# Selective scan with a ternary layer: preparation spread to one large VectorE operation a slot

### What does this kernel compute?

```python
proj = x @ x_proj_w.T + x_proj_b
dt_r, Bm, C = split(proj, [64, 80])
dt = softplus(dt_r @ dt_proj_w.T + dt_proj_b)
dA = exp(einsum('bld,dn->bldn', dt, -exp(A_log)))
dBX = (dt * x)[..., None] * Bm[:, :, None, :]
h[l] = dA[l] * h[l - 1] + dBX[l]              # the scan along l
s = einsum('bldn,bln->bld', h, C)
x = layernorm(x + s)
w = ternary(ffn_weight) * alpha               # -1, 0, 1 by 0.7 * mean |w|
out = layernorm(x + x @ w.T + ffn_bias)
```

### Which lines change?

The steps of `prep` and `post` get other slots. The softplus chain of VectorE (relu_plus, less_rounded, plus_log, u_of) goes from slots 2, 3, 3, 4 and 5, 6, 6, 8 to 1, 2, 3, 4 and 6, 7, 8, 9; statistics go from slots 5, 9, 12, 15 to 5, 10, 12, 16 (slot 0 of the next chunk). The steps of the other engines and the transfers are moved with them.

```diff
-STATS = {5: (0, 0), 9: (0, 1), 12: (1, 0), 15: (1, 1)}
+STATS = {5: (0, 0), 10: (0, 1), 12: (1, 0), UPC: (1, 1)}
...
# SyncE: c_save from slot 1 to 0, store(i-2, 1) from 2 to 3, u_save(nxt, 1) from 11 to 12, u_load(nxt, 1) from 13 to 14
...
# GpSimd prep
-                if s in (4, 7):
-                    first_products(c, (s - 4) // 3)
+                if s in (4, 9):
+                    first_products(c, (s - 4) // 5)
...
# ScalarE prep
-                if (s, place) == (0, 1):
+                if (s, place) == (-1, 1):
                     act.wait_ge(S["proj_ps"], c.times(1, 2))
...
-                if (s, place) == (1, 1):
+                if (s, place) == (0, 1):
                     exp_of(c, 0)
+                if (s, place) == (1, 0):
+                    one_more(c, 0)
                 if (s, place) == (2, 0):
-                    one_more(c, 0)
+                    log_of(c, 0)
                     b_part1(c)
-                if (s, place) == (2, 1):
-                    log_of(c, 0)
...
                 if (s, place) == (5, 0):
                     u_part1(c, 0)
-                    one_more(c, 1)
                     first_exps(c, 0)
                 if (s, place) == (5, 1):
-                    log_of(c, 1)
+                    one_more(c, 1)
                 if (s, place) == (6, 0):
                     u_part2(c, 0)
                 if (s, place) == (7, 0):
+                    log_of(c, 1)
                     u_part3(c, 0)
# ... u_part1 to 3 of half 1 from slots 9, 10, 11 to 10, 11, 12
# ScalarE post: rstd_of(c, 0, 1), normalise(c, 1), xn_transposed(c, 1), rstd_of(c, 1, 1), normalise_out(c, 1) a slot later
...
# VectorE prep
-                    if step == ((2, 0), (5, 0))[q]:
+                    if step == ((1, 0), (6, 0))[q]:
                         relu_plus(c, q)
-                    if step == ((3, 0), (6, 0))[q]:
+                    if step == ((2, 0), (7, 0))[q]:
                         less_rounded(c, q)
-                    if step == ((3, 1), (6, 1))[q]:
+                    if step == ((3, 0), (8, 0))[q]:
                         plus_log(c, q)
-                    if step == ((4, 0), (8, 0))[q]:
+                    if step == ((4, 0), (9, 0))[q]:
                         u_of(c, q)
...
-                for k, q, s0 in ((0, 0, 6), (0, 1, 10), (1, 0, 13), (1, 1, UPC)):
+                for k, q, s0 in ((0, 0, 6), (0, 1, 11), (1, 0, 13), (1, 1, UPC + 1)):
...
# TensorE prep
+                if step == (-2, 1):
+                    project(c, 0)
                 if step == (-1, 0):
-                    project(c, 0)
+                    project(c, 1)
                 if step == (0, 0):
-                    project(c, 1)
-                if step == (1, 0):
                     z_of(c, 0)
...
# ... u_transposed(c, 1) and take_part(c, 1, .) from slots 8, 9, 10 to 9, 10, 11
# TensorE post: xn_of(c, 1) and ffn(c, 1, .) from slots 12, 13, 14 to 13, 14, 15
```

More of the change, by code:

```diff
@@ L262, in slot @@
                 prev = i + -1
+                if s == 0 and nxt.exists():
+                    c_save(nxt)
                 if s == 1 and i.exists():
                     c_load(i, 1, 1, unit(prev, 15) + 1 if prev.exists() else None)
[L265 to L268, removed]
                 if s == 3 and i.exists():
                     c_load(i, 1, 2, unit(i, 1) + 1 if prev.exists() else None)
+                if s == 3 and (i + -2).exists():
+                    store(i + -2, 1)
                 if s == 5 and nxt.exists():
@@ L287, in slot @@
                     c_load(nxt, 0, 2, unit(i, 9) + 1)
+                if s == 12 and nxt.exists():
                     u_save(nxt, 1)
@@ L290, in slot @@
                     c_load(nxt, 0, 3, unit(i, 11) + 1)
+                if s == 14 and nxt.exists():
                     u_load(nxt, 1)
@@ L518, in prep @@
                 if (s, place) == (7, 0):
+                    log_of(c, 1)
                     u_part3(c, 0)
-                if (s, place) == (9, 0):
+                if (s, place) == (10, 0):
                     u_part1(c, 1)
-                if (s, place) == (10, 0):
+                if (s, place) == (11, 0):
                     u_part2(c, 1)
-                if (s, place) == (11, 0):
+                    first_exps(c, 1)
+                if (s, place) == (12, 0):
                     u_part3(c, 1)
-                    first_exps(c, 1)
             def copy_y(c, h, ts, last):
@@ L585, in post @@
                     xn_transposed(c, 0)
-                if (s, place) == (9, 1):
+                if (s, place) == (10, 1):
                     rstd_of(c, 0, 1)
-                if (s, place) == (10, 1):
+                if (s, place) == (11, 1):
                     normalise(c, 1)
                 if (s, place) == (12, 1):
-                    xn_transposed(c, 1)
                     rstd_of(c, 1, 0)
                 if (s, place) == (13, 1):
+                    xn_transposed(c, 1)
                     normalise_out(c, 0)
-                if (s, place) == (15, 1):
+                if (s, place) == (UPC, 1):
                     rstd_of(c, 1, 1)
-                if (s, place) == (16, 1):
+                if (s, place) == (UPC + 1, 1):
                     normalise_out(c, 1)
@@ L632, in _ @@
                                      bias=proj_bias[:]).then_inc(S["proj_ok"], 1)
-            for s in range(1, UPC):
+            for s in range(UPC):
                 for place in range(2):
@@ L642, in _ @@
                 decays(first, 0, k)
+            prep(first + 1, -1, 1)
             for i in range(NCH + 2):
@@ L953, in prep @@
                     take_part(c, 0, 1)
-                if step == (8, 1):
+                if step == (9, 1):
                     u_transposed(c, 1)
-                if step == (9, 1):
+                if step == (10, 1):
                     take_part(c, 1, 0)
-                if step == (10, 1):
+                if step == (11, 1):
                     take_part(c, 1, 1)
@@ L996, in post @@
                     ffn(c, 0, 1)
-                if step == (12, 0):
+                if step == (13, 0):
                     xn_of(c, 1)
-                if step == (13, 0):
+                if step == (14, 0):
                     ffn(c, 1, 0)
-                if step == (14, 0):
+                if step == (15, 0):
                     ffn(c, 1, 1)
@@ L1037, in _ @@
             fill(first, 0)
-            project(first + 1, 0)
+            prep(first + 1, -2, 1)
+            prep(first + 1, -1, 0)
             for i in range(NCH):
```

### What did one profiled run look like?

The page is one execution under the profiler, slowest core; times in us unless marked ns, Lnnn a source line. Parts: engine busy times, 40 slices in busy tenths (PEclk is TensorE's granted clock), DMA queues, the critical chain, the costliest instruction groups (busy, mean ns, idle before and its releaser), DMA issues.

```text
span 819.6 us, 19489 instructions
## 1 busy us (share of the span) xinstructions
PE 692.5 (84%) x7206; PEld 608.3 (74%) x7206; DVE 731.9 (89%) x775; ACT 593.7 (72%) x1173; POOL 682.4 (83%) x571
## 2 busy tenths in 40 slices
PE   4258979899897989989797989989798998979885
PEld 2137768788787878878687878878787887878773
DVE  4238999999999999999999999999999999999991
ACT  3536677877877787788777787787778788777533
POOL 2027999899998989899898989999898989899980
PEclk9978999999999999999999999999999999999996
DMA  2795959798796969889695979869596888869200
GB/s 82 104 224 147 172 152 205 176 195 204 135 192 173 183 177 195 191 164 223 142 191 163 178 185 198 212 135 208 153 194 172 196 188 186 201 133 198 78 26 26
DMA packets 189043, 136.47 MB, mean 167 GB/s; under 512 B 84946, under 2 KB 168724, under 8 KB 188948
## 3 DMA queue, kind: packets, MB, share of 16 engines
q1 hardware_dynamic: 187986, 134.42, 75.3%
q10 hardware_dynamic: 962, 0.80, 0.3%
HBM read 111.59 MB, written 23.59 MB: 165 GB/s over the span
## 4 chain that ended last, share of the span: by engine, by line
POOL 73%; issue 22%; PE 2%; POOLq 1%; ACT 1%; DMA 1%; SPq 0%; DVE 0%; ACTq 0%; DVEq 0%
POOL states L392 63%; POOL past L360 6%; POOL a_first L375 2%; POOL carry L365 1%; PE misc L986 1%; DMA dtw<-in_dt_b 1%; PE misc L1027 0%; POOLq L359 0%; POOLq L134 0%; SPq L310 0%; PE y L874 0%; PE misc L912 0%; POOLq L391 0%; PE misc L972 0%; ACT e_t L566 0%
## 5 line engine op out<-in xcount | busy, mean ns | idle before, releaser
L392 POOL TENSOR_TENSOR states<-states,c_all 128x1024 f32<-128x1024 f32 x256 | 604.9, 2365 | 21.0 <-DVE states L679 2.2
L679 DVE TENSOR_TENSOR_SCAN states<-decay,dbx 128x1024 f32<-128x1024 f32 x256 | 583.4, 2280 | 32.4 <-PE dbx L846 16.3
L417 ACT ACTIVATE decay<-dtt,a_neg 128x508 f32<-128x508 f32 x512 | 332.4, 711 | 0.0
L846 PE MATMUL dbx<-b_diag,u_stack 128*128 128x64 bf16 x4096 | 273.5, 247 | 36.7 <-DMA u_stack<-u_scr 21.2
L846 PEld LDWEIGHTS dbx<-b_diag,u_stack 128*128 128x128 bf16 x4096 | 247.8, 122 | 55.6 <-DMA u_stack<-u_scr 23.0
L874 PE MATMUL y<-ident,states 128*128 128x128 f32 x2048 | 270.9, 276 | 8.5 <-POOL states L392 5.4
L874 PEld LDWEIGHTS y<-ident,states 128*128 128x128 f32 x2048 | 235.6, 143 | 35.6 <-POOL states L392 13.7
L360 POOL TENSOR_TENSOR past<-a_first,states 128x8 f32<-128x8 f32 x192 | 53.3, 278 | 73.5 <-DVE states L679 71.9
L986 PE MATMUL misc<-w_ffn,e_t 128*128 128x256 f32 x256 | 74.1, 413 | 0.0
L544 ACT ACTIVATE rstd<-stats,eps_col 128x2 f32<-128x2 f32 x64 | 18.7, 292 | 56.9 <-DVE stats L743 56.9
L455 ACT ACTIVATE u_parts<-misc 128x512 bf16<-128x512 f32 x32 | 19.1, 596 | 51.1 <-PE misc L921 51.1
(11 more groups left out here) (71 smaller groups left out, 535.3 us busy)
## 6 DMA issues: line engine op xcount, KB each, us to landing
c_all<-c_scr SPq DMA_DIRECT2D x128, 512.0 KB, 7.2
u_stack<-u_scr SPq DMA_DIRECT2D x256, 128.0 KB, 6.2
u_scr<-u_parts SPq DMA_DIRECT2D x32, 384.0 KB, 5.4
out_y<-xs SPq DMA_DIRECT2D x32, 256.0 KB, 7.1
xt<-in_x_t SPq DMA_DIRECT2D x14, 512.0 KB, 7.1
b_diag<-b_scr SPq DMA_DIRECT2D x256, 8.0 KB
b_scr<-b_parts SPq DMA_DIRECT2D x16, 128.0 KB, 2.2
xt<-in_x_t SPq DMA_DIRECT2D x2, 256.0 KB, 4.3
```

Source lines behind the costliest of these rows:

```text
L392: nc.gpsimd.tensor_tensor(h[:], h[:], c_all[:, g // H, ls], ALU.mult).then_inc(S["prod_ok"], 1)
L417: nc.scalar.activation(decay[g][:, :, j, 1:LS], dtt[c.par][:, h, :].rearrange("p (s l) -> p s l", l=LS)[:, :, 1:LS], ACT.Exp, scale=a_neg[ ...
L679: nc.vector.tensor_tensor_scan(out=states[r][:].rearrange("p g l -> p (g l)"), data0=decay[g][:, ls].rearrange("p g l -> p (g l)"), data1= ...
L846: last = nc.tensor.matmul(dbx[r][:, b, :, k * BL:(k + 1) * BL].rearrange("p g l -> p l g"), u_stack[c.par][:, blk, h * P:(h + 1) * P], b_d ...
```

### How fast was the old version?

| what | before |
|---|---|
| time, median of 3 | 827.71 us |
| profiled execution: time, span | 821.46 us, 819.6 us |
| VectorE (DVE) busy | 731.9 us, 89% |
| GpSimd (POOL) busy | 682.4 us, 83% |
| TensorE (PE) busy | 692.5 us, 84% |
| ScalarE (ACT) busy | 593.7 us, 72% |
| scans, DVE, 256 | 583.4 us, 2280 ns each |

### Faster or slower?

The kernel now needs 4.4% more time.

The changed kernel takes 863.22 us (median of 4 runs, 861.37 to 864.45) against 828.37 us for the kernel before in the same comparison: ratio 1.0437, 95% interval 1.0407 to 1.0467. It is 35 us slower. The profiled execution took 862.76 us with a span of 861.0 us (before 821.46 and 819.6 us). The profiled execution of before was faster than those timed here (825.28 to 829.35 us), so the two traces differ by 41 us where the medians differ by 35.

The account below looks back on a forecast made before the run. VectorE was taken to set the pace, busy 89% of the span inside a chunk. Added waiting before slot 8 (7.4 us), a nearly paid extra operation and 2 us off for evener slots gave 833 us, range 816 to 843.

Parts of the forecast that it names:

- The stretch before slot 8: From slot 4's ut product to slot 8's scan: ScalarE's w_t moves behind a wait, so 11.27 us against 10.74 us.
- What that wait was worth: Later start of slot 8's scan: 0.53 us more a chunk, 7.4 us over fourteen chunks.
- Where I expect as much waiting as before: Slots 14 and 15: TensorE's two projections move next to the two ffn products, with no added waiting expected.
- 2 us for evener slots: Whole kernel: 2 us taken off the forecast time because VectorE's slots become evener.
- the extra operation "nearly paid": Outside the stretch: one more large VectorE operation, about 0.4 us, nearly paid by parting slot 3's pair, about 0.35 us.
- The other side: Before slot 8: ScalarE keeps its 0.70 us wait, 9.97 us replace 10.74 us, about 817 us; faster by over 0.5%: 0.3.

### Why was the prediction wrong?

The forecast was 833 us, slower by under 1%, range 816 to 843; the time is 863.22 us. The direction held, the size did not. The main cause is that two engines that feed VectorE came late: VectorE's wait for TensorE's fills of dbx grew from 16.2 to 40.1 us, and its wait for ScalarE's decays from 8.9 to 22.9 us. The forecast had the second and put the first at nothing.

**The stretch before slot 8: right.** The forecast said that on ScalarE the w_t operation moves behind the wait for GpSimd's a_first while the logarithm stays in the gapless stretch, so that from the ut product of slot 4 to the scan of slot 8 it takes 11.27 us instead of 10.74. The trace after shows 11.27 us, with a wait for the decays of 1.66 us instead of 0.70.

**What that wait was worth: right in most chunks, with a term missing.** The forecast priced the stretch at 0.53 us in each of 14 chunks, 7.4 us, and the median over the chunks is 0.53 us. What was not in the sum: in two chunks TensorE was granted 0.50 of its clock (1.2 GHz) for about 5 us after this stretch, late fills and a held-up product followed, and these chunks took 52.1 and 52.2 us instead of about 49, about 6 us together. With w_t put ahead of the wait and the logarithm behind the decays, the changed kernel took 843.04 instead of 863.22 us, and from the third chunk on none is longer than 48.7 us. These 20 us are more than the stretch had cost, as this order is better than that of before: the stretch then takes 10.23 us, 0.5 us less than before the change. The Trainium skill (TensorE: Matmul & The Clock Gate, "What's actually happening") says that the clock follows how busy the engine has been. The trace agrees in part: PE was busy for 4.75 of the 7 us around one fall, but each of these 14 chunks has such a stretch, and the clock fell in only seven of them (in chunk 2, with PE busy for 4.17 of the 7 us, it did not).

**"Where I expect as much waiting as before": the step that failed.** The forecast saw that the two projections move next to the two ffn products (those of the linear layer) in slots 14 and 15, and called that neutral. VectorE waited 40.1 us for TensorE's fills instead of 16.2. Slot 0 went from 2.43 to 4.38 us; in chunks 1 to 14 its waits for fills come to 17.9 us against 0.8 before. TensorE needed 3.9 us for each of slots 14 and 15, against 2.66 to 3.05 us before, while the change had left VectorE nothing but the scan in slot 15 too, so that it came through the two in 4.9 us. The total work of TensorE is the same; its slack in these slots was not. Three runs bear on it. With the last transposes and the two last ffn products half a slot to a slot and a half sooner, the kernel took 859.2 us, and most of the wait moved from slot 0 to slot 15 (2.78 to 3.79 us). With half of the sums of the last two ffn products left out, and ScalarE's order mended as above, it took 831.72 instead of 843.04 us: less work for TensorE there is what helps. And with only the projections and the first half's softplus sooner, the kernel before went from 826.47 to 834.1 us, with slot 15 at 4.26 instead of 3.41 us.

**"2 us for evener slots", and the extra operation "nearly paid": wrong sign in sum.** Parting the pairs did shorten slots 3, 5 and 6 by 1.59 us a chunk. But three large operations moved into other slots (1, 7 and 10), at about 0.42 us each, 1.26 us. That leaves 0.3 us, against about 1.0 us more waiting at slot 8 and some 1.8 us more at the other late slots, 0 and 12 above all. The likely reason, not tested slot by slot, is that slots were full or empty by VectorE's count, and the engines that feed it had been using the longer slots to catch up.

**The other side** that the forecast named, ScalarE keeping its old wait and the time falling to 817 us, did not come: even with that wait back at 0.6 us the kernel took 843.04 us.

What stays open: with ScalarE's order mended and half of the last sums left out, 831.72 us is still above the kernel before (ratio 1.0049 to 1.011). The traces show a late fill in slot 12 (3.49 instead of 3.08 us, with the same operations of VectorE in that slot), the stretched product for shift below, and in that kernel 5.2 us of waits for the state that GpSimd carries over; none was tried alone.

### What carries over to other kernels?

When operations are spread over slots so that one engine's load is even, lay out the same table for every engine that feeds it: the sum of each one's work by slot against the time in which the leading engine will now pass that slot. A slot emptied on the leading engine is a slot in which the others lose their time to catch up. Work that the next deadline does not need must not stand, in program order, between a wait and the operations that the deadline needs. When a move only shifts a wait to the neighbour slot, as it did here with TensorE, look at the engine's work over the whole stretch and give it less there.

### What did the hardware show that was not expected?

A tiny VectorE operation with two SBUF inputs can be held for the length of a GpSimd operation. The product for shift (128x2) took about 0.15 us when no GpSimd operation was running; in the changed kernel 30 of 64 took over 0.3 us. All 30 end within 0.06 us of a GpSimd operation that had started before them, and of the 30 that took under 0.2 us none lies inside one. The group before and after (busy us, mean ns):

```profile
L754 DVE SCALAR_TENSOR_TENSOR shift<-stats,rstd 128x2 f32<-128x2 f32 x64 | 13.3, 209 | 4.9 <-ACT rstd L546 4.9
L757 DVE SCALAR_TENSOR_TENSOR shift<-stats,rstd 128x2 f32<-128x2 f32 x64 | 26.2, 410 | 4.2 <-ACT rstd L548 4.2
```

The one of slot 6 in the timeline after, from 462.25 us, lasted 0.54 us and ended as GpSimd's multiplication did (GpSimd's rows after):

```profile
460.41 2.36 POOL L394 TENSOR_TENSOR states<-states,c_all 128x1024 f32<-128x1024 f32 x1
462.73 0.22 POOL L367 TENSOR_TENSOR carry<-a_first,states 128x8 f32<-128x8 f32 x1
```

In slot 6 this cost nothing, since the scan of slot 8 waited for ScalarE anyway; in slot 11, where nothing hid it, the slot grew from 2.45 to 2.69 us. With the last statistics back in slot 15, from the kernel with ScalarE's order mended and the last ffn products sooner, three of these products took 2.24 us each in slot 0 and took back what that edit had saved. VectorE's operations of 512 elements a lane with one input in PSUM (those of the softplus) kept 0.69 us inside the same multiplications. The Trainium skill (SBUF — State Buffer, "SBUF: two separate sides") says that the port pair that VectorE and GpSimd share is an exclusive lock, held for the whole instruction by whichever starts first, also between a VectorE operation with two SBUF inputs and a GpSimd operation that reads SBUF. The trace with the statistics back agrees: 435.03 + 2.24 = 437.27 us for the product and 434.90 + 2.35 = 437.25 us for the multiplication that had started before it.
